# Last layer of a four-layer model: batches written out, the next batch's input prepared during the current one, masks read from PSUM, diagonals by products

## The edit

The four batches are written out in the program instead of looped over. The statistics of the next batch stand among the current one's VectorE work, its normalising moves to GpSimd, its turning on TensorE before the output product. The channel tiles share four banks (4 to 7), with three padded buffers for two. Masks read C.B from its bank rather than ScalarE's copy, which now leaves out the diagonal block and the last tile; masks 2 and 3 move ahead of the first decayed product. The diagonal of C.B comes from a VectorE product of B and C and four one-column matmuls with ones, not from a masked copy and a reduction. The first hidden tile moves ahead of the last C.B, and the down product waits for the last remainders only where it reads them.

```diff
+    TURNED, STEP, FAR, PADS = 4, 6, 5, 3
+    CHANNEL_BANK = (7, 4, 5, 6, 7, 4)
+    Z_ORDER = (1, 2, 3, 0)
...
 # GpSimd
+            def normalise(b):
+                pool.wait_ge(var_ready, b)
+                nc.gpsimd.tensor_tensor(rstd[:, :], rstd[:, :], k.minus_half[:, 0:TT], ALU.pow).then_inc(rstd_ready, 1)
+                pool.wait_ge(xt_made, CT * b)
+                nc.gpsimd.tensor_tensor(xn[:, :, :], k.x[:, b, :, :], mv[:, :, 0:1].broadcast_to([P, TT, C]), ALU.subtract).then_inc(centred, 1)
...
+                nc.gpsimd.tensor_tensor(xn[:, :, :], xn[:, :, :], rstd[:, :].unsqueeze(2).broadcast_to([P, TT, C]), ALU.mult).then_inc(xn_ready, 1)
-            with pool.Fori(0, B) as b:
+            rest_of_input(0)
+            for b in range(B):
...
-                invert(b + 1)
+                if b + 1 < B:
+                    normalise(b + 1)
...
 # ScalarE
-                    if n >= 2:
-                        act.wait_ge(tapped, b * XBC + (n - 1))
+                    if n >= PADS:
+                        act.wait_ge(tapped, b * XBC + (n - PADS + 1))
...
-                for t in range(TT):
-                    act.wait_ge(cb_made, b * TT + (t + 1))
-                    nc.scalar.activation(cb[:, t, t * P:S], ps[4 + t][:, t * P:S], ACT.Copy).then_inc(cb_ready, 1)
+                for t in range(TT - 1):
+                    act.wait_ge(cbm_ready, b * TT + (t + 1))
+                    nc.scalar.activation(cb[:, t, (t + 1) * P:S], ps[4 + t][:, (t + 1) * P:S], ACT.Copy).then_inc(cb_ready, 1)
...
 # VectorE
-                    diagonal = cb[:, T, T * P:(T + 1) * P]
+                    diagonal = ps[4 + T][:, T * P:(T + 1) * P]
...
                 for T in range(2):
-                    dve.wait_ge(cb_ready, b * TT + (T + 1))
+                    dve.wait_ge(cb_made, b * TT + (T + 1))
                     mask(T)
-                for t in range(TT):
-                    last = nc.vector.tensor_tensor(on_diag[:, t, :], cb[:, t, t * P:(t + 1) * P], k.ident[:, :], ALU.mult)
-                own.link(last)
-                own.link(nc.vector.tensor_reduce(diag[:, :], on_diag[:, :, :], axis=AX.X, op=ALU.add))
-                for t in range(TT):
-                    last = nc.vector.scalar_tensor_tensor(coef[:, t, :], dt[:, t, :], diag[:, t:t + 1], SKIP, ALU.mult, ALU.add)
-                last.then_inc(coef_ready, 1)
+                nc.vector.tensor_tensor(junk[:, :], conv[:, NT, :], conv[:, NT + 1, :], ALU.mult).then_inc(squared, 1)
+                dve.wait_ge(cb_made, b * TT + 3)
+                mask(2)
+                dve.wait_ge(cb_made, b * TT + TT)
+                mask(3)
+                dve.wait_ge(diag_made, b + 1)
+                (nc.vector.tensor_tensor(coef[:, :, :], dt[:, :, :], ps[7][:, 0:TT].unsqueeze(2).broadcast_to([P, TT, L3_HEADS]), ALU.mult)
+                 .then_inc(diag_read, 1))
                 take_decayed(0)
+                gated(0)
+                take_decayed(1)
...
+                statistics(0)
...
-                norm_stats(k, dve, own, lambda t: k.x[:, b + 1, t, :], stats, mv, rstd, var_ready)
...
-                normalise(b + 1)
+                if b + 1 < B:
+                    copy_turned(b + 1)
...
 # TensorE
-            with pe.Fori(0, B) as b:
-                pe.wait_ge(xn_ready, b + 1)
+            def turn_input(b):
+                if b:
+                    pe.wait_ge(xn_ready, b)
+                    pe.wait_ge(yt_ready, (b - 1) * NT + 2)
                 for c in range(CT):
                     for t in range(TT):
-                        last = nc.tensor.transpose(ps[c][:, t * P:(t + 1) * P], xn[:, t, c * P:(c + 1) * P], k.ident[:, :])
+                        last = nc.tensor.transpose(ps[TURNED + c][:, t * P:(t + 1) * P], xn[:, t, c * P:(c + 1) * P], k.ident[:, :])
                     last.then_inc(xt_made, 1)
...
                 for t in range(TT):
-                    pe.wait_ge(z_ready, b * TT + (t + 1))
+                    if t == TT - 1:
+                        pe.wait_ge(split, b + 1)
+                        pe.wait_ge(up_loaded, 16)
+                        pe.wait_ge(xtok_ready, b * TT + 2)
+                        hidden(b, 0)
+                        pe.wait_ge(squared, b + 1)
+                        for T in range(TT):
+                            last = nc.tensor.matmul(ps[7][:, T:T + 1], junk[:, T * P:(T + 1) * P], k.ones[:, 0:1], start=True, stop=True)
+                        last.then_inc(diag_made, 1)
                     nc.tensor.matmul(ps[4 + t][:, t * P:S], conv[:, NT, t * P:(t + 1) * P], conv[:, NT + 1, t * P:S],
                                      start=True, stop=True).then_inc(cb_made, 1)
...
-                pe.wait_ge(hsplit, b * FT + FT)
...
+                        if t == 0 and j >= FT - 2:
+                            pe.wait_ge(hsplit, b * FT + j + 1)
...
-                pe.wait_ge(yt_ready, b * NT + NT)
+                if b + 1 < B:
+                    turn_input(b + 1)
...
-                pe.wait_ge(x_done, b * TT + TT)
+            pe.wait_ge(x_done, B * TT)
```

More of the change, by code:

```diff
@@ L2029, in layer3 @@
         xlo = sb("xlo", [P, CT, S], FP16)
-        padded = sb("padded", [P, 2, TAPS - 1 + S])
+        padded = sb("padded", [P, PADS, TAPS - 1 + S])
         conv = sb("conv", [P, XBC, S])
@@ L2068, in layer3 @@
         rstd_ready = sem("rstd_ready")
+        summed = sem("summed")
+        centred = sem("centred")
+        squared = sem("squared")
+        diag_made = sem("diag_made")
+        diag_read = sem("diag_read")
         xn_ready = sem("xn_ready")
@@ L2146, in _ @@
                 nc.gpsimd.tensor_tensor(xlo[:, :, :], xnT[:, :, :], xhi[:, :, :], ALU.subtract).then_inc(split, 1)
+            def normalise(b):
+                pool.wait_ge(var_ready, b)
+                nc.gpsimd.tensor_tensor(rstd[:, :], rstd[:, :], k.minus_half[:, 0:TT], ALU.pow).then_inc(rstd_ready, 1)
+                pool.wait_ge(xt_made, CT * b)
+                nc.gpsimd.tensor_tensor(xn[:, :, :], k.x[:, b, :, :], mv[:, :, 0:1].broadcast_to([P, TT, C]),
+                                        ALU.subtract).then_inc(centred, 1)
+                pool.wait_ge(centred, b)
+                pool.wait_ge(rstd_ready, b)
+                nc.gpsimd.tensor_tensor(xn[:, :, :], xn[:, :, :], rstd[:, :].unsqueeze(2).broadcast_to([P, TT, C]),
+                                        ALU.mult).then_inc(xn_ready, 1)
+            rest_of_input(0)
+            for b in range(B):
                 def scale_across(i):
@@ L2174, in _, with copy_turned @@
             act.wait_ge(zeroed, 1)
+            def copy_turned(b):
+                act.wait_ge(xt_made, CT * b + 1)
+                nc.scalar.activation(xnT[:, 0, :], ps[TURNED][:, :], ACT.Copy).then_inc(xt_act, 1)
+                act.wait_ge(xt_act, b + 1)
+                act.wait_ge(xt_dve, b + 1)
+                nc.scalar.activation(xhi[:, :, :], xnT[:, :, :], ACT.Copy).then_inc(xhi_ready, 1)
             def square_tiles(b, tiles):
@@ L2189, in spans @@
                 act.wait_ge(sums_made, b * 3 + 2)
-                nc.scalar.activation(decay[:, L256, :, :].rearrange("p t h -> p (t h)"), ps[4][:, 0:TT * L3_HEADS],
+                nc.scalar.activation(decay[:, L256, :, :].rearrange("p t h -> p (t h)"), ps[FAR][:, 0:TT * L3_HEADS],
                                      ACT.Exp).then_inc(decay_ready, 1)
[L2193 to L2198, removed]
+            copy_turned(0)
+            for b in range(B):
                 act.wait_ge(size_ready, b + 1)
@@ L2201, in _ @@
                 for n in range(XBC):
-                    if n == 3:
+                    if n == PADS + 1:
                         spans(b)
-                    if n == 4:
+                    if n == PADS + 2:
                         act.wait_ge(sums_made, b * 3 + 3)
@@ L2209, in _ @@
                     act.wait_ge(c_made, b * XBC + (n + 1))
-                    if n >= 2:
-                        act.wait_ge(tapped, b * XBC + (n - 1))
-                    nc.scalar.activation(padded[:, n % 2, TAPS - 1:TAPS - 1 + S], ps[2 + n][:, :], ACT.Copy)
-                    nc.scalar.activation(conv[:, n, :], ps[2 + n][:, :], ACT.Copy,
+                    if n >= PADS:
+                        act.wait_ge(tapped, b * XBC + (n - PADS + 1))
+                    nc.scalar.activation(padded[:, n % PADS, TAPS - 1:TAPS - 1 + S], ps[CHANNEL_BANK[n]][:, :], ACT.Copy)
+                    nc.scalar.activation(conv[:, n, :], ps[CHANNEL_BANK[n]][:, :], ACT.Copy,
                                          scale=w.taps[:, n, TAPS - 1:TAPS]).then_inc(c_read, 1)
@@ L2218, in _ @@
                     if 0 < n <= TT:
+                        t = Z_ORDER[n - 1]
                         act.wait_ge(z_made, b * TT + n)
-                        nc.scalar.activation(z[:, n - 1, :], ps[3 + n][:, :], ACT.Silu).then_inc(z_ready, 1)
+                        nc.scalar.activation(z[:, t, :], ps[4 + t][:, :], ACT.Silu).then_inc(z_ready, 1)
```

(107 more changed lines are left out.)

18 lines of the change are left out of this document (6 added, 12 removed).

## What the kernel has to compute

```python
def _L3_attn_ref(x, W_in, conv_w, dt_bias, A_log, D, norm_w, W_out):   # HID 512, H 64 heads of P 8, N 128, K 4, Q 128
    zxbcdt = x @ W_in.T                          # z 512 | xBC 768 | dt 64
    xBC = _causal_conv_silu(xBC, conv_w)         # 4 taps, depthwise
    dt = softplus(dt_raw + dt_bias);  A = -exp(A_log)
    cum = cumsum(dt * A) in chunks of Q
    M = (C_i . B_j) * exp(cum_i - cum_j) * dt_j  # lower triangle, by head
    Yd = M @ xs                                  # within a chunk
    Yoff = states carried between chunks
    y = Yd + Yoff + D * xs
    yz = y * silu(z)
    return (yz * rsqrt(mean(yz * yz) + EPS) * norm_w) @ W_out.T

def _L3_ffn_ref(x, w1, w2, w3):                  # ternary weights, hidden 704
    return bitlinear(sigmoid(bitlinear(x, w1)) * bitlinear(x, w2), w3)
```

## Where the time went without the edit

| what | us |
|---|---|
| median of 3 runs (lowest, highest) | 1078.39 (1074.21, 1080.43) |
| profiled execution: its own time / span of the core | 1071.52 / 1069.7 |
| busy, share of span: PE, DVE, ACT, POOL | 89%, 71%, 44%, 39% |
| granted TensorE clock, mean | 0.968 |
| last layer, one batch (start of the turning to the next: 741.14, 849.83) | 108.7 |
| in it, busy: PE, DVE, ACT, POOL | 94.6, 80.5, 36.2, 41.6 |

### Profiler output for the unedited kernel

The page is one execution under the profiler, slowest core; times in us unless marked ns, Lnnn a source line. Parts: engine busy times, 40 slices in busy tenths (PEclk is TensorE's granted clock), DMA queues, the critical chain, the costliest instruction groups (busy, mean ns, idle before and its releaser), DMA issues. The chain is left out here.

```text
span 1069.7 us, 13252 instructions
## 1 busy us (share of the span) xinstructions
PE 951.6 (89%) x4462; PEld 476.9 (45%) x4466; DVE 755.2 (71%) x1377; ACT 466.3 (44%) x772; POOL 421.9 (39%) x439
## 2 busy tenths in 40 slices
PE   5999899799999998779999979898988899889886
PEld 2776555233333333436555565226522552255224
DVE  3768565788787885476867637875887587758874
ACT  3333244167666666554654526113611262126211
POOL 2221475554444440153643611661076107610760
PEclk9999999699999999889999989999999999999999
DMA  8600072222222100300000010000000000000000
GB/s 295 237 16 16 16 195 101 70 61 60 61 54 68 48 15 1 140 1 16 9 8 15 1 43 1 0 1 20 0 0 0 20 0 0 0 20 0 0 0 20
DMA packets 28926, 43.46 MB, mean 41 GB/s; under 512 B 6512, under 2 KB 22080, under 8 KB 28480
## 3 DMA queue, kind: packets, MB, share of 16 engines
q1 hardware_dynamic: 28880, 42.87, 13.0%
HBM read 31.38 MB, written 11.27 MB: 40 GB/s over the span
## 5 line engine op out<-in xcount | busy, mean ns | idle before, releaser
L2161 POOL TENSOR_TENSOR l_scaled<-l_X,l_source 128x512 f32<-128x512 f32 x112 | 131.5, 1202 | 150.2 <-ACT l_X L2223 110.6
L1102 DVE TENSOR_REDUCE l_nmax<-banks 128x1 f32<-128x512 f32 (+1 forms) x165 | 147.9, 930 | 34.4 <-PE banks L1211 33.2
L1057 ACT ACTIVATE l1b_PT<-banks 128x512 f32<-128x512 f32 (+1 forms) x176 | 134.1, 793 | 66.5 <-PE banks L1224 65.9
L1211 PE MATMUL banks<-l_KQ 96*128 96x512 bf16 x240 | 82.0, 395 | 8.4 <-DVE l_nmax L1102 5.5
L2532 PE MATMUL banks<-l_scaled,l_cbm 128*64 128x512 f32 x224 | 63.5, 653 | 27.6 <-DVE l_cbm L2306 13.3
L1224 PE MATMUL banks<-l_KQ 99*128 99x512 bf16 x256 | 85.6, 388 | 2.1 <-ACT l1b_PT L1057 2.1
L2236 ACT ACTIVATE l_hhi<-l_h 128x512 f16<-128x512 f32 (+1 forms) x24 | 15.1, 630 | 163.0 <-DVE l_h L2351 163.0
L1238 PE MATMUL banks<-l1b_PT,l1b_V 128*32 128x512 f32 x512 | 68.2, 605 | 0.0
L2553 PE MATMUL banks<-l_decayed,w_place 64*128 64x512 f32 x224 | 64.6, 654 | 0.0
L2265 DVE SCALAR_TENSOR_TENSOR l_conv<-l_padded,w_taps,l_conv 128x512 f32<-128x512 f32 x72 | 53.0, 751 | 8.8 <-ACT l_conv L2213 7.1
L1783 PE MATMUL banks<-l_xhi,l_ternary 128*128 128x512 f16 x128 | 50.6, 395 | 9.1 <-DVE l_h L1713 9.1
(11 more groups left out here) (337 smaller groups left out, 2079.7 us busy)
## 6 DMA issues: line engine op xcount, KB each, us to landing
l_split<-l1a_parts SPq DMA_DIRECT2D x16, 384.0 KB, 3.3
l_KQ<-l_split SPq DMA_DIRECT2D x48, 128.0 KB, 3.0
l_KQ<-l_split SPq DMA_DIRECT2D x16, 192.0 KB, 3.2
l_KQ<-l_split SPq DMA_DIRECT2D x48, 64.0 KB, 2.8
w_ternary<-l_tern_out SPq DMA_DIRECT2D x7, 384.0 KB, 2.3
x<-in_x SPq DMA_DIRECT2D x4, 512.0 KB, 9.2
l_raw<-in_w_gate_up SPq DMA_DIRECT2D x2, 1024.0 KB, 10.3
out<-x SPq DMA_DIRECT2D x4, 512.0 KB, 3.0
```

The source lines that it names most:

```text
L1057: nc.scalar.activation(PT[:, first:first + size, :], source, ACT.Exp, scale=SCALE).then_inc(p_ready, 1)
L1102: nc.vector.tensor_reduce(nmax[:, H % 2, first:first + size], source, axis=AX.X, op=ALU.max, negate=True).then_inc(smax_read, 1)
L1211: last = nc.tensor.matmul(ps[bank + m][:, :], KQ[pairs, QUERY, g, j, t * P:(t + 1) * P], KQ[pairs, KEY, g, j, :], start=True, stop=True)
L2161: nc.gpsimd.tensor_tensor(by_head(scaled[:, (2 * u + m) % 4, :]), by_head(X[:, T, :]), spread(source[:, level, T, :]), ALU.mult).then_inc( ...
```

## A guess before measuring

TensorE was taken to bound the last layer's batch ends and front, GpSimd's scaling its middle. Boundaries 11 us plus 18 us within four batches made 29 us off 1078.4: 1049 us, range 1037 to 1062.

## Measured

Faster: a run takes 4.1% less time than it did.

The changed kernel takes 1030.01 us (median of 4 runs, 1028.58 to 1034.31) against 1076.52 us for the kernel before in the same comparison, which is 46.5 us less by these two medians. The ratio on record is 0.9594, 95% interval 0.9553 to 0.9634, and that is some 44 us.

What follows compares the result with a forecast made beforehand.

Steps and rivals of the forecast that it cites:

- Writing the loops out: Last layer's four batches: each becomes a first pass through its code, 110.6 us against 108.7 here, said to cost little.
- The boundary, 3.6 us at each of three places: Between batches: input turned while ScalarE copies yT, copies under the output product; 3.6 us go three times, 11 us.
- The first decayed product 2.6 us earlier: Front of each batch: bank masks and no diagonal chain, less added work, start it some 2.6 us earlier, convolution included.
- The whole term of 4.6 us a batch: Each last-layer batch: earlier first decayed product, mid-stage and down product together give 4.6 us, 18 for four.
- the masks' behaviour: Front of each batch: masks reading banks stay unslowed beside GpSimd, taken at about 1.1 us a tile.
- Mid-stage, 0.8 us: Middle of each batch: mask 3 no longer holds the eighth product, about 0.8 us, TensorE being nearly full there.
- the down product, 1.2 us: Each batch's down product: waits only at its own tile, not 1.36 us for the last half-precision remainder; about 1.2 us.
- The way to the other side: Front: bank masks still 4 us each beside GpSimd, first decayed product about 7 us later, 1087 us; slower given 0.03.

## Review

### Why the forecast had the direction and missed the size

The forecast was 29 us less, 11 from the boundaries between batches and 4.6 in each of four batches; 44 us came off by the ratio, 42.3 in the last layer of the two profiles.

**The main cause.** Most of the gain lies at the front of each batch, where VectorE's work ahead of the products became shorter: its masks read C.B from PSUM banks, and of the chain of small operations for the diagonal one is left ahead of the first decayed product. By the traces, 27.8 of the 42.3 us went between the begins of the four batches and their down products, 12.1 at the three boundaries and 2.4 behind the last down product. Of the 27.8, 20.1 had gone by the first decayed product (VectorE's product of a result and its decay). With masks, diagonal and order at the front as before, and all else changed, the last layer took 16.4 us more and the kernel 1051.3 us instead of 1030.0. Within the front, the masks count most: the same order with masks read from ScalarE's copy in SBUF cost 17.7 us in the last layer, of which a part is the wait for that copy (the masks began 1.25 us later). The diagonal chain put back on VectorE alone cost 7.1 us. These don't add up, since each delay hides part of the other.

With the next batch turned only after the current one's last store, and all else changed, the kernel took 1047.0 us, 17 us more. This is more than the boundaries gave: 3.4 us at each of the three places is TensorE's clock, which fell there and had not fallen in the old kernel. Writing the loops out, done alone on the old kernel, took 3.6 us off the last layer, 0.6 of it at each boundary and 1.1 behind the last batch; the forecast had put that at next to nothing. What the third padded buffer, the order of the banks and the down product's later wait gave was not undone singly. By the traces they are small: with the front as before, the first product still came at 34.83 us of a middle batch rather than 36.11, and the stretch before the down product was 1.4 us shorter.

**The boundary, 3.6 us at each of three places: right.** The traces show 4.05, of which about 0.6 came with the written-out loops. The turning fits into the pause before the output product, GpSimd has normalised in time (done at 813.1 us, turning at 822.6), and the copies lie under the product.

**The first decayed product 2.6 us earlier: the step that failed.** It was worked out from one batch, in which the four coefficient operations took 0.87 us and the diagonal chain, from the masks' end to the first decayed product, 2.4 us. There it came true: 38.21 us after the batch's begin became 35.38. In the three other batches of the old kernel GpSimd's second round of scaling ran beside the coefficient operations, these took 4.1 us, and the chain took 5.6. The first decayed product came 5.1, 6.1, 2.8 and 6.1 us earlier, 20.1 us in all against 10.4 forecast. This term alone is 9.7 of the 13 us by which the last layer's gain exceeded the forecast. The whole term of 4.6 us a batch up to the down product measured 5.9, 8.0, 6.1 and 7.8, together 27.8 rather than 18.4.

**What held VectorE up.** Small VectorE operations with two inputs in SBUF took about 1.0 us each beside running GpSimd operations (of 1.07 us each) and 0.15 to 0.2 alone; masks that read C.B from a bank took 1.0 us for seven in either case, and the reduction 0.67 beside GpSimd and 0.69 without it. The Trainium skill, in "SBUF — State Buffer", section "Who interferes with whom", states that a VectorE instruction with two SBUF inputs contends with a GpSimd one that reads SBUF, and that one with at most one SBUF input does not, outside VectorE's two-port modes. The trace agrees, with 1.93 us for fourteen masks from banks and 3.90 from the copy. The forecast had the masks' behaviour from the trace and got them right (1.1 us a tile, 1.0 measured), but did not ask which other operations of the chain behaved as the masks did.

**The clock, not in the sum.** Both middle batches were granted 0.98 of full clock before and 1.00 after. As an estimate that is worth at most about 2 us a batch (0.02 of 108.7). In one of them the next product took 1.90 us rather than 1.08, behind pauses of 2.28 and 2.38 us. But in a batch at full clock throughout, the old front still cost 4.25 us, so the clock is the smaller part there.

**Is the hold-up by itself the cause? Only in part.** Making GpSimd wait for the coefficients on the old kernel brought all of these operations down to 0.87 us, and the time stayed (0.9994, interval 0.9973 to 1.0015). GpSimd began its second round 1.2 us later a batch, and in one batch the clock fell at the boundary, which put its first product 3.1 us later. In the old kernel itself, the batch with the short coefficient operations was only 1.9 us shorter than the one before it, though its first decayed product came 3.2 us earlier. In the changed kernel the chain is short without a later GpSimd. That this is why the gain holds there fits these runs but isn't isolated by them.

**Mid-stage, 0.8 us, and the down product, 1.2 us.** From the first decayed product to the first product of the second pair of tiles, 0.5 and 1.8 us went in the two middle batches, 2.0 in all four together against 3.2 forecast. From there to the down product 1.4 went in each, near the forecast.

**The way to the other side**, that masks from banks would cost 4 us a tile, didn't happen: 1.0. Even with all masks read from SBUF, tiles 2 and 3 took 1.0 us each, since GpSimd, waiting for TensorE, had stopped.

### What to carry to other kernels

Before an operation on the critical path is costed, look at it in every round of the loop, not in one: a single round may be the only one in which its neighbour was idle. Where VectorE and GpSimd work side by side, let VectorE's short operations on the path read one input from PSUM, since here an operation of 0.2 us cost 1 us otherwise, and don't expect the same gain from merely moving GpSimd back. A short piece of TensorE work put into a pause is worth its own time. Undoing such a move can cost more than the move gave, as here, where the clock fell that had stayed up in the old kernel.

### What the runs showed of the hardware

- Small VectorE operations with two SBUF inputs, back to back, advance by about one for each GpSimd operation: four in 4.09 us, seven in 4.01 and 4.64 us, while GpSimd's took 1.07 us each; alone they go at 0.87 us for four and 1.02 for seven. A larger one, 512 columns wide with two SBUF inputs, took 1.25 us beside GpSimd and 0.68 alone.
- TensorE's clock fell to half behind pauses of 1.10 and 0.88 us with 1.09 us of transposes between them, when the turning was late, at all three boundaries, and stayed down for about 6 us. The kernel before had pauses of 1.66 and 0.88 us at the same place and kept its clock there, and with GpSimd waiting for the coefficients it kept it at two of three. With its loops written out the old kernel had the same 1.10 and 0.87 us, and one of 1.20 us before the output product besides, and kept it at all three. So the length of these pauses alone doesn't decide it; what does, these runs don't settle.
- The last layer began between 632 and 638 us in kernels that differ in that layer alone. The cause stays open; comparisons of medians across kernels can carry up to 5 us of it.
